# A graph layer on one core: a SyncE-loaded tile every eight groups, more projection buffers, another split of the scalar residual

**Profile.** One profiled execution on the slowest core, in us unless ns is written; L12 is line 12 of the kernel. 1 busy time (PEld: TensorE's weight loads), 2 busy tenths in 40 slices (PEclk: granted clock), 3 DMA queues, 4 the chain that ended last, 5 costly groups with the idle time before them and its releaser, 6 DMA issues.

```text
span 2084.6 us, 57401 instructions
## 1 busy us (share of the span) xinstructions
PE 1853.4 (89%) x18510; PEld 1025.0 (49%) x18510; DVE 1491.4 (72%) x3613; ACT 524.9 (25%) x1006; POOL 1493.2 (72%) x1582
## 2 busy tenths in 40 slices
PE   5798889898988989898889999999999999999964
PEld 5354444444444444444445555555555555545543
DVE  4577666766766667666767877778787877787758
ACT  2222222222222222222222222222222222222225
POOL 2777777777777777777777777777777777777712
PEclk8799999999999999999999999999999999999985
DMA  8344444444444444444444444444444444444403
GB/s 304 110 117 116 117 116 118 116 116 118 117 116 116 119 117 116 119 116 116 117 117 115 117 119 116 117 117 116 117 119 117 116 119 116 116 118 117 114 18 127
DMA packets 132036, 248.25 MB, mean 119 GB/s; under 512 B 58864, under 2 KB 73856, under 8 KB 131680
## 3 DMA queue, kind: packets, MB, share of 16 engines
q0 software_dynamic: 74256, 202.87, 34.1%
q1 hardware_dynamic: 50816, 34.46, 5.8%
q10 hardware_dynamic: 6608, 6.55, 0.9%
HBM read 230.64 MB, written 13.11 MB: 117 GB/s over the span
## 4 chain that ended last, share of the span: by engine, by line
POOL 44%; issue 19%; PE 16%; DVE 8%; DMA 4%; SPq 4%; DVEq 1%; ACT 1%; POOLq 0%; ACTq 0%
POOL near_X L526 43%; DVE near_prod L725 4%; PE near_tpw_ps L565 4%; DMA near_X<-up_rows,edges 4%; PE near_hid_ps L552 2%; PE near_sum_ps L589 2%; SPq L511 2%; PE near_sum_ps L586 2%; SPq L507 2%; PE near_hid_ps L547 2%; PE near_hid_ps L542 1%; PE near_tile_ps L1282 1%; PE near_sum_ps L600 1%; DVE near_prod L721 1%; DMA rbf<-rbf_in_dram 1%
## 5 line engine op out<-in xcount | busy, mean ns | idle before, releaser
L526 POOL DMA_INDIRECT near_X<-up_rows,edges x1547 | 1462.8, 946 | 511.7 <-issue 497.1
L725 DVE TENSOR_TENSOR near_prod<-near_tpw_ps,near_X 128x384 f32<-128x384 f32 x1564 | 789.2, 545 | 0.0
L721 DVE TENSOR_TENSOR near_prod<-near_tpw_ps,near_X 128x256 f32<-128x256 f32 x782 | 325.2, 416 | 453.0 <-DMA near_X<-up_rows,edges 307.4
L653 ACT ACTIVATE near_hid<-near_hid_ps 128x512 f32<-128x512 f32 x588 | 351.1, 597 | 1062.9 <-PE near_hid_ps L552 483.9
L565 PE MATMUL near_tpw_ps<-table,near_hid 64*128 64x256 f32 x3136 | 463.9, 412 | 2.1 <-DVE near_prod L725 2.1
L565 PEld LDWEIGHTS near_tpw_ps<-table,near_hid 64*128 64x128 f32 x3136 | 280.6, 191 | 198.1 <-issue 115.9
L586 PE MATMUL near_sum_ps<-near_prod,near_hot 128*24 128x256 f32 x3130 | 251.8, 393 | 119.2 <-DVE sums L735 119.1
L589 PE MATMUL near_sum_ps<-near_prod,near_hot 128*24 128x128 f32 x9378 | 336.9, 276 | 0.0
L589 PEld LDWEIGHTS near_sum_ps<-near_prod,near_hot 128*24 128x24 f32 x9378 | 276.4, 104 | 71.4 <-issue 4.2
L542 PE MATMUL near_hid_ps<-rbf,table 32*128 32x512 f32 x392 | 225.6, 656 | 45.9 <-issue 45.1
L552 PE MATMUL near_hid_ps<-near_hid,table 128*128 128x512 f32 x392 | 229.8, 669 | 1.4 <-ACT near_hid L653 1.4
(11 more groups left out here) (134 smaller groups left out, 688.7 us busy)
## 6 DMA issues: line engine op xcount, KB each, us to landing
near_X<-up_rows SPq DMA_DIRECT2D x2048, 1.0 KB
near_X<-up_rows,edges POOLq DMA_INDIRECT x1547
rbf<-rbf_in_dram SPq DMA_DIRECT2D x196, 64.0 KB
x<-x_cm_dram SPq DMA_DIRECT2D x12, 512.0 KB, 13.6
up_rows<-up_sb ACTq DMA_DIRECT2D x12, 512.0 KB, 3.0
out_dram<-fin_y SPq DMA_DIRECT2D x12, 512.0 KB, 2.9
edges<-edges_in_dram SPq DMA_DIRECT2D x196, 20.0 KB
table<-table_dram SPq DMA_DIRECT2D x1, 998.0 KB, 9.2
```

The costliest lines, as they stand in the source:

```text
L526: pool.indirect_dma_start(out=X[u][:, t, :], out_offset=None, in_=up_dram[:, :], in_offset=bass.IndirectOffsetOnAxis(ap=idx[u][:, t:t + 1] ...
L653: nc.scalar.activation(out[:, :], hid_ps[:, :], ACT.Silu).then_inc((act1, act2, act3)[layer], 1)
L721: nc.vector.tensor_tensor(prod[u % 2][:, t, 0::7, :], tpw_ps[b][:, 0:n, 0::3, :], X[u][:, from_t, 0:C].unsqueeze(2).to_broadcast([P, n, 2, ...
L725: done = nc.vector.tensor_tensor(prod[u % 2][:, t, 1 + 3 * v:4 + 3 * v, :], tpw_ps[b][:, 0:n, 1 + v:2 + v, :].to_broadcast([P, n, 3, C]), ...
```

**Old kernel.**

| | us |
|---|---|
| median of 3 runs | 2086.77 (2086.31 to 2087.63) |
| the profiled execution, its own time | 2086.36 |
| its span in the trace | 2084.6 |
| busy: TensorE matmul / VectorE / ScalarE / GpSimd | 1853.4 / 1491.4 / 524.9 / 1493.2 |
| first gather, last gather begin | 53.18, 1986.13 |
| TensorE busy in 500 to 600 | 88.99 of 100 |
| TensorE busy in 1500 to 1700 | 195.69 of 200 |
| GpSimd waits, most of them: issue | 497.1 in total |
| moved by DMA in 0 to 52 | 15.83 MB, mean 304 GB/s |

**Computes.**

```python
up0 = h0 @ W_up0; up1 = einsum('ncx,cd->ndx', h1, W_up1)        # projection, per node
r = silu(silu(silu(edge_rbf @ M1) @ M2) @ M3)                   # per edge
tpw = (r @ M4).reshape(-1, 4, C)
x0, x1 = up0[snd], up1[snd]                                     # gather by source
m0e = tpw[:, 0] * x0 * sh0 + tpw[:, 3] * sum_x(x1 * sh1) / sqrt(3)
m1e = tpw[:, 1] * x0 * sh1 + tpw[:, 2] * x1 * sh0
msg0, msg1 = segment_sum(m0e, rcv), segment_sum(m1e, rcv)       # per destination
A0 = msg0 @ W_lin0; A1 = msg1 @ W_lin1; vv = sum_x(A1 * A1)
B0, B1 = polynomials of A0 and vv (times A1 for B1)
o0 = B0 @ WB0 + h0 @ Wsc0; o1 = B1 @ WB1 + h1 @ Wsc1
n0, n1 = o0 normalized over all nodes with gamma0, beta0; o1 scaled by its norm over all nodes and gamma1
out = layernorm(x + concat(n0, n1))
```

**Change tried.**

- A turn has two rounds of four groups instead of three: SyncE loads one tile every eight groups, 24 tiles in all and not 16. Its 128 rows go in seven bundles instead of ten. The bounds are rounded to multiples of four: 16, 20, 16, 20, 16, 20 and 20 rows. The last two bundles of a tile are issued in the first two groups of the next turn.
- Each chunk of the projection has its own output buffer, and ScalarE no longer waits for the store of two chunks earlier.
- The first of the two late node tiles starts in the step of the last group, in another PSUM bank; its polynomial is worked by VectorE after the add of the last group but one. One more condition that the inputs allow this goes into the check of the destinations.
- In the last phase the scaling of the scalar features goes from GpSimd to ScalarE, and the addition of x to TensorE, which transposes both by matmuls with the identity into one sum. GpSimd does nothing there.

```diff
-TURN = 3
-BUNDLES = SLOTS * TURN - 2
+TURN = 2
+BUNDLES = SLOTS * TURN - 1
...
 def bundle(q):
 
-    return q * P // BUNDLES, (q + 1) * P // BUNDLES
+    return P // 4 * q // BUNDLES * 4, P // 4 * (q + 1) // BUNDLES * 4
...
-            complete = sb("complete", [P, sz.early])
+            complete = sb("complete", [P, sz.early + 1])
...
-            up_sb = [sb(f"up_sb{s}", [P, CH, 2, J, C]) for s in range(2)]
+            up_sb = [sb(f"up_sb{k}", [P, len(tiles), 2, J, C]) for k, tiles in enumerate(chunks)]
...
                 def project(k):
                     s = k % 2
-                    at_least(act, up_out[s], 16 * (k // 2))
                     for q, t in enumerate(chunks[k]):
                         act.wait_ge(up_done, t + 1)
-                        nc.scalar.activation(up_sb[s][:, q, :, :, :].rearrange("p h j c -> p j h c"),
+                        nc.scalar.activation(up_sb[k][:, q, :, :, :].rearrange("p h j c -> p j h c"),
                                              up_ps[s][q][:, :, :, :], ACT.Copy).then_inc(copied, 1)
                     act.wait_ge(copied, chunks[k].stop)
                     act.dma_start(
                         up_dram[2 * P * chunks[k].start:2 * P * chunks[k].stop, :].rearrange("(q p) f -> p q f", p=P),
-                        up_sb[s][:, 0:len(chunks[k]), :, :, :].rearrange("p q h j c -> p (q h) (j c)"),
+                        up_sb[k][:, :, :, :, :].rearrange("p q h j c -> p (q h) (j c)"),
                     ).then_inc(up_out[s], 16)
...
-                    out=complete[:, :], in0=lane_row[:, 0:sz.early], scalar=float(-2 * P),
+                    out=complete[:, sz.early:], in0=lane_row[:, sz.early:sz.early + 1], scalar=float(-2 * P),
+                    in1=first_f[:, G - 2:G - 1], op0=ALU.mult, op1=ALU.add)
+                nc.vector.scalar_tensor_tensor(
+                    out=complete[:, 0:sz.early], in0=lane_row[:, 0:sz.early], scalar=float(-2 * P),
                     in1=first_f[:, SLOTS * sz.node_from - 1:SLOTS * (sz.node_from + sz.early) - 1:SLOTS],
...
-        late_ps = [tpw_ps[s][:, :, :, :].rearrange("p k j c -> p (k j c)").rearrange("p (j n) -> p j n", j=J)
-                   for s in range(2)]
+
+        late_ps = {sz.early: hid_ps[:, :].rearrange("p (j n) -> p j n", j=J),
+                   sz.early + 1: tpw_ps[0][:, :, :, :].rearrange("p k j c -> p (k j c)").rearrange(
+                       "p (j n) -> p j n", j=J)}
...
-                if phase == 0 and not (isinstance(m, int) and m < 1):
-                    fetch_rows(m - 1, BUNDLES - 1)
+                if phase < 2 and not (isinstance(m, int) and m < 1):
+                    fetch_rows(m - 1, BUNDLES - 2 + phase)
...
+                if static and g == G - 1:
+                    pe.wait_ge(added, G - 2)
+                    node.linear(pe, sz.early, 1, late_ps[sz.early])
...
-                for k in range(sz.early, sz.tiles):
-                    pe.wait_ge(node.o_squared, k - 1)
-                    node.linear(pe, k, k % 2, late_ps[k % 2])
-                for k in range(sz.early, sz.tiles):
-                    node.back(pe, k, k % 2, late_ps[k % 2])
+                node.linear(pe, sz.early + 1, 0, late_ps[sz.early + 1])
+                node.back(pe, sz.early, 1, late_ps[sz.early])
+                node.back(pe, sz.early + 1, 0, late_ps[sz.early + 1])
...
+                if static and g == G - 1:
+                    node.take(act, sz.early, 1, late_ps[sz.early], 0)
...
-                for k in range(sz.early, sz.tiles):
-                    node.take(act, k, k % 2, late_ps[k % 2], k - 1)
-                for k in range(sz.early, sz.tiles):
-                    node.give(act, k, k % 2, late_ps[k % 2])
+                node.take(act, sz.early + 1, 0, late_ps[sz.early + 1], sz.early)
+                node.give(act, sz.early, 1, late_ps[sz.early])
+                node.give(act, sz.early + 1, 0, late_ps[sz.early + 1])
...
                     add_nodes(g - 2)
+                if static and g == G:
+                    for part in range(9):
+                        node.contract(dve, sz.early, 1, acc, part)
...
                 node.add_up(dve, sz.early - 1)
-                for k in range(sz.early, sz.tiles):
-                    for part in range(9):
-                        node.contract(dve, k, k % 2, acc, part)
+                for part in range(9):
+                    node.contract(dve, sz.early + 1, 0, acc, part)
                 for k in range(sz.early, sz.tiles):
                     node.add_up(dve, k)
...
-                pe.wait_ge(scalars_done, m + 1)
+                pe.wait_ge(scaled, m + 1)
                 pe.wait_ge(z_done, 2 * (m + 1))
                 for q, t in enumerate(tiles):
                     at_least(pe, y_done, t - 2 * Q + 1)
-                    for j in range(J):
+
+                    nc.tensor.matmul(z_ps[s][q][:, 0, :], z[s][:, q, 0, :], identity[:, :], start=True, stop=False)
+                    nc.tensor.matmul(z_ps[s][q][:, 0, :], x[:, t, 0, :], identity[:, :], start=False, stop=True)
+                    for j in range(1, J):
                         last = nc.tensor.transpose(z_ps[s][q][:, j, :], z[s][:, q, j, :],
                                                    identity[:, :])
                     last.then_inc(z_turned, 1)
...
+            def scale_scalars(m):
+                tiles, s = batches[m], m % 2
+                at_least(act, z_turned, tiles.start - Q)
+                nc.scalar.activation(z[s][:, 0:len(tiles), 0, :], o[:, 0, tiles.start:tiles.stop, 0, :], ACT.Identity,
+                                     bias=shift[:, 1:2], scale=gain[:, 2:3]).then_inc(scaled, 1)
+
+            act.wait_ge(gain_step, 4)
+            for m in range(2):
+                scale_scalars(m)
             for m, tiles in enumerate(batches):
                 s, used = m % 2, len(tiles)
                 act.wait_ge(mv_done, 2 * tiles.stop)
                 nc.scalar.activation(sd[s][:, 0:used, :], mv[s][:, 0:used, :, 1], ACT.Sqrt,
                                      bias=eps_col[:, 0:1]).then_inc(sd_done, 1)
+                if m + 2 < len(batches):
+                    scale_scalars(m + 2)
...
-        @block.gpsimd
-        def _(pool):
-
-            pool.wait_ge(gain_step, 4)
-            for m, tiles in enumerate(batches):
-                s, of = m % 2, slice(tiles.start, tiles.stop)
-                to = z[s][:, 0:len(tiles), 0, :]
-                at_least(pool, z_turned, tiles.start - Q)
-                nc.gpsimd.tensor_scalar(to, o[:, 0, of, 0, :], gain[:, 2:3], shift[:, 1:2], ALU.mult,
-                                        ALU.add).then_inc(scaled, 1)
-                pool.wait_ge(scaled, m + 1)
-                nc.gpsimd.tensor_tensor(to, to, x[:, of, 0, :], ALU.add).then_inc(scalars_done, 1)
```

More of the change, by code:

```diff
@@ L1407, in finish @@
         y_done = sem("y_done")
-        scaled, scalars_done = sem("scaled"), sem("scalars_done")
+        scaled = sem("scaled")
         y_out = [sem(f"y_out{s}") for s in range(2)]
```

**After the run.** Run time stayed within half a per cent, up by 0.21%.

The changed kernel takes 2089.21 us (median; 2083.8 to 2097.3), the kernel before 2086.01 (2082.57 to 2087.63): ratio 1.0021, 95% interval 1.0012 to 1.0030. It is a little slower; the forecast was 2064. The profiled execution took 2086.56 us (span 2084.8), less than most, so the trace understates the loss by some 3 us.

What follows compares the result with a forecast made beforehand. GpSimd was taken as the bound through most of the edge phase, with TensorE 95 to 98% busy in the second half. The terms -8.5 - 6 - 7 - 1.5 = -23 gave 2064 us, range 2056 to 2073.

Steps and rivals of the forecast that it cites:

- The step that failed: Edge phase: SyncE carries 128 rows in seven steps, 70 us against 79 per turn of eight groups, and keeps up, barely.
- A large step: SyncE in the edge phase: edge loads, value loads and 20 rows for one group, put at 10.9 us.
- A small one: SyncE in the edge phase: a step with 16 rows, put at 8.8 us.
- The gathers' term: Edge phase: 24 hand tiles for 16 take eight gathers off GpSimd, -10.0 us at full worth, counted as -8.5.
- The other three terms: Outside the gathers: projection -6 us, last phase -7 us, one late node tile started earlier -1.5 us.
- one misread row: Last phase: VectorE's residual takes 1.21 us while GpSimd works and 0.75 us when it does not.
- The projection with a buffer per chunk: Projection: ScalarE's 4.99 us wait for a store goes with 13 buffers, only DMA throughput is left: -6 us.
- The last phase: Last phase: about 0.6 us goes for each of ten batches, and 1 us at the first: -7 us.
- the microsecond counted at the first batch: Last phase: 1 us saved at the first batch, part of the -7 us.
- The late tile: Starting one late node tile earlier gives -1.5 us, as its contraction partly delays the last add.
- The strongest way to slower: SyncE's 20-row value loads cost 5.1 us, a turn about 91 us for 79, about 2350 us; slower had chance 0.03.
- TensorE, at 95 to 98% busy: Second half of the edge phase: TensorE this busy, so the gathers' -10.0 us was counted as -8.5.

**Why the prediction was wrong.**

The forecast was 2064 us, 23 less; the kernel takes 2089.2 against 2086.0 (ratio 1.0021, interval 1.0012 to 1.0030).

**The step that failed: SyncE's seven steps per turn add up to 70 us against the 79 of a turn, so that it "keeps up, barely".** A turn is the eight groups in which SyncE loads one tile row by row (the hand tile); a step is its work for one group, the edge loads and a bundle of 20 rows (large) or 16 (small). A back edge is the jump from the end of a loop's body to its start; each engine has its own, one per turn. Main cause: in the second half SyncE's chain for one hand tile, with its own back edge and a wait behind VectorE's back edge in it, takes 81.4 us per turn and GpSimd needs 78.8. Let SyncE alone pass its back edge half as often, with the rows, the tiles and all other engines' programs unchanged, and the kernel takes 2064.4 us (ratio to before 0.9901) in place of 2089.2 (1.0021). The sum of 70 us had two faults:

- *The work.* A large step was forecast at 10.9 us and mostly takes 10.9 to 11.0, by luck: the value loads were put 0.4 us too high and the edge loads with their gaps as much too low. A small one, forecast at 8.8, mostly takes 9.4, and the eighth step, without rows, another 2.9; the sum left that one out. Where the trace has no back edge and hardly a wait, a turn takes 75.2 us (from 1007.57 to 1082.77), not 70.
- *What was left out.* SyncE's back edge adds 2.6 to 3.2 us per turn. That alone would still fit: 75.2 + 2.8 = 78.0, against GpSimd's 78.8. In the second half 2.9 us more per turn pass, on average, while SyncE waits for VectorE, which idles some 3 us at its own back edge: 80.9 in all, and nine turns measure 81.4 on average. With VectorE's back edge in every second turn only, the turns with it took 81.5 to 83.0 us in the first half and those without 78.4 to 79.1.

**Why it can't be averaged out.** There is one buffer for the hand tile. Its first row may be fetched only when the tile before is used, and the last comes in the second group of the next turn. SyncE's chain closes in a ring: row issues, landing, VectorE's product, row issues. A mean share of 70 out of 79 looked like room; in a ring it is a length. Once SyncE is late the edge loads, which it issues in between, are late too: GpSimd loses 14.3 us between 1550 and 1895 us, and after its last gather (begun at 1984.52) 20.3 us pass to the last product, 11.7 before.

**The gathers' term was right in itself.** The forecast took 8.5 us for eight gathers fewer. With two turns written out in the loop's body on all engines the kernel takes 2063.8 us, and with the hand part alone undone (a hand tile every twelve groups, as before) 2072.5 on the same chip: 8.7 us, once SyncE keeps up. As delivered, the hand part costs 2089.2 - 2072.5 = 17 us.

**The other three terms held together, with one misread row.** Alone, with the hand part undone, they give 2086.5 - 2072.5 = 14 us; 14.5 were forecast. The projection with a buffer per chunk lets the gathers begin 6.1 us earlier (forecast 6). The last phase is 5.5 us shorter (forecast 7): VectorE's larger residual fell from 1.21 to 0.74 us, a batch from 4.11 to 3.46; the microsecond counted at the first batch did not come (6.1 us from the first residual to the third before, 6.2 after). The Trainium skill ("GPSIMD Engine Reference", section "Key points") says that GpSimd shares its SBUF interfaces with VectorE and contends with its instructions that have two SBUF inputs, as this residual has. The traces agree: the residual takes 0.74 or 0.75 us after, where GpSimd does nothing, and 1.21 before, beside GpSimd's addition of x. But the forecast took its row of 0.75 us for one with GpSimd idle; beside it GpSimd was scaling, and there GpSimd was the one held up (1.34 us in place of 0.56). The late tile gives 1.3 us (forecast 1.5).

**The strongest way to slower was near and not it.** The forecast named SyncE, and 2350 us: the loads of the row numbers into registers might cost as much per value as in bundles that do not begin at a multiple of four. The aligned loads turned out cheap: from the end of the load before to the first row 1.60 us pass for 20 values and 1.38 for 16, where 2.0 and 1.6 were forecast. The engine was right; the back edge was in neither sum, though the trace of the kernel before showed it on SyncE itself, at all twelve of its back edges. SyncE there after a bundle in the body, and after the bundle before the back edge:

```profile
1562.45 5.58 SPq L511 DMA_DIRECT2D near_X<-up_rows  x13
1568.39 0.36 SPq L213 DMA_DIRECT2D edges<-edges_in_dram  x1
...
1572.35 5.22 SPq L511 DMA_DIRECT2D near_X<-up_rows  x13
1580.63 0.36 SPq L213 DMA_DIRECT2D edges<-edges_in_dram  x1
```

The next load follows 0.36 us after the rows in the one place and 3.06 in the other (2.9 to 3.3 at the twelve). It cost nothing there, because SyncE had room: it waited 411.6 us for VectorE in all. VectorE's stall stood there too (3.40 us before 1728.25).

TensorE, at 95 to 98% busy in the second half before, was not what failed: with SyncE issuing half as many DMAs for a hand tile, a turn kept to 79.0 us, though VectorE's back edges were all still there. Nor was it TensorE's clock: the changed kernel's fastest run had a granted clock of 0.950 and took 2083.8 us, while with two turns in the body on all engines a run at 0.942 took 2064.7.

**What to carry to other kernels.**

An engine that issues DMAs in a loop is a worker with a chain of its own. Add up its whole ring, with the wait that reopens its buffer and with the loop's back edge, and hold that length, not a busy share, against the bound it is to stay under. The trace at hand shows the price of the back edge: the gap at the body's end, less the same gap inside the body. When a loop is made shorter, each engine passes its back edge more often; for an engine with no room, write out more turns on that engine alone.

**What the runs showed of the hardware.**

A back edge (the jump from the end of a loop's body to its start) costs an engine about 3 us, or next to nothing, depending on its program. SyncE's step across it takes 12.0 to 12.6 us in place of 9.4. In the changed kernel VectorE stands 2.9 to 3.4 us at each of its back edges of the second half, where node work lengthens its body, and at most 0.5 us before 1240 us, where the body of eight groups is shorter; with twelve groups in the body (the kernel before) or sixteen it also stands in the first half, 3.1 to 3.4 us. The packets of the instruction queues moved along: with nothing but SyncE's body changed, q14 had 206 packets with one turn in it and 174 with two, and 80 when the body held half the row issues. The other engines' bodies move it too: with two turns in theirs it had 225 with one turn in SyncE's and 194 with two. The Trainium skill ("Runtime: NRT & Kernel Launch", section "Instruction fetch mechanics") states that a taken branch whose target is no longer in the engine's instruction window makes it fetch the target by DMA before it goes on. The stalls and the packets agree with that; that the stall is this fetch is argued from the two, not shown by itself. The page gives no duration for it; here a stall is some 3 us.

A one-row DMA addressed by a register costs SyncE 0.41 us of issue (20 in 8.10 us), and one that moves two rows costs no more (8 in 3.23 us), so halving the number halves the work.
